# Two post-norm layers on Trainium2: the first attention unit's scores ahead of the value tile, key masks and output weight roundings on GpSimd, stacked keys sent first

## The chip, the cores and the metric

The kernel runs on all 8 cores of one Trainium2 chip, one program per core with no exchange between them. The metric is the device time in microseconds of the slowest core, and the median over runs is quoted. In what follows PE is TensorE, DVE is VectorE, ACT is ScalarE, POOL is GpSimd and SP is the queue that issues most DMAs.

## What is computed

A stack of four residual blocks, each followed by a layer norm, on 4 sequences of 256 tokens and 512 features: (1) causal attention with 32 query heads of 16 and 8 key/value heads, (2) a linear layer with weights dequantised from integer codes and block scales, (3) attention with 32 heads of 128 and an ALiBi-like bias, (4) a linear layer with ternary weights. Cut to the first block, which the change touches:

```python
q = (x @ Wq + bq).reshape(B, S, 32, 16);  k = (x @ Wk + bk).reshape(B, S, 8, 16);  v = (x @ Wv + bv)...
scores = einsum('bhqd,bhkd->bhqk', q, repeat(k, 4)) / sqrt(16)
p = softmax(where(causal, scores, -1e9))
x = layernorm(x + einsum('bhqk,bhkd->bhqd', p, repeat(v, 4)) @ Wo + bo)
```

## The kernel before, in words

Each core holds two 128-token tiles of one sequence, an earlier one and its own, and computes its own tile of the output. All products are made in float32r, a rounded 32-bit format: each operand is split into a high part (rounded) and a low part (the rest), and a product is three matmuls (helper `three`, L1107): high by high, high by low, low by high.

**Projections.** `project0` (L1123) makes six transposed tiles in the order of A_USES (k, q0 to q3, v), each in its own PSUM bank (A_BANK, L73), in two halves of the 512 input features. A tile's half is 6 matmuls. The loop at L1147 does all six first halves, then all six second halves. ACT writes the high part of k and of each q (`q_or_k`, L722), DVE the low part (L884), and then DVE takes v (L920). Tile q_i holds head i of each of the 8 groups, 16 rows for each group.

**Units.** The first attention has 16 units: unit n is group n % 8 with its 4 heads, for the own tile (n < 8, 256 keys) and then for the earlier tile (128 keys). A unit passes through `scores0` on PE (two halves of two heads, L1153), `unit_min` on DVE (two fused add-and-minimum operations for a half, L337), `unit_exp` on ACT (two exponentials for a half, L353), `unit_rec` on DVE (L362), `unit_norm` on POOL (L372), `unit_turn` on PE (transposes, L392), `part_hi` on ACT (L412), `part_lo` on DVE (L418) and `values0` on PE (L1176). The order in each engine's queue is written out by hand, with exponentials two units ahead of the transposed parts.

**Keys.** Scores of one group need k with the other groups' rows zeroed. For groups 0 and 1 the key is multiplied by a 0/1 column for high and low part (`direct_k` on ACT, L731, four operations of 256 columns) and the scores are `three` products. For the other groups the three terms are stacked along the contraction in `stacked`: high keys under high queries, low keys under high queries, high keys under low queries, in blocks of 32 rows, so that one matmul does all three. There the keys are masked by parity (`mask_k` on ACT, L726, and one POOL product, L656), and SP copies the pieces by DMA, five for each pair of groups (L618), after it has waited for all of q3, both masked high keys, the masked low key and two memsets (L609 to L612). Behind these, SP issues X, the biases, the second block's codes and scales, and the later weights.

**Values.** v is turned on PE behind unit 0's scores (L1243), and its high and low part are written into zeroed tiles Vzh and Vzl (L765, L929), which POOL zeroes at L658 and L659, behind the masking product.

**Output weights.** Wo is split in four pieces: high parts on ACT (`wo0_split_hi`, three at L758 ahead of unit 0's exponentials, the fourth at L786 in unit 5), low parts on POOL (`wo0_split_lo`, L557).

The order around the change on PE is:

```python
for part in range(X_PARTS):           # L1147: k, q0..q3, v
...
scores0(0)                            # L1240, waits for q3's low part and both halves of direct_k(0)
pe.wait_ge(a_read, a_use("v") + 1)    # then two transposes of v, scores0(1), scores0(2)
```

Of the kernel before, what the change touches and what calls it, by code (L numbers as in the profile page):

```python
# [26 lines left out]
P = 128  # L27
# [37 lines left out]
UNSTACKED = (0, 1)  # L65
STACK_ORDER = (1, 2, 3, 0)
# [6 lines left out]
A_BANK = [2, 3, 4, 5, 0, 6, 5]  # L73
# [3 lines left out]
def a_use(what):  # L77
    return A_USES.index(what)
# [41 lines left out]
def hold(eng, semaphore, count):  # L120

    eng.wait_ge(semaphore, count)
    eng.nop(nofuse=True)


def two_layers(nc, x_in, xt_in, first_in, w0_in, tables_in, qv_in, qs_in, wo0_in, bias_in, chunks_in, codes_in, out):
    root = ExitStack()
    with root:
# [3 lines left out]
        def sem(name):  # L132
            return root.enter_context(nc.semaphore(name))
# [89 lines left out]
        k_direct = [t[:].rearrange("p c t -> p (c t)").rearrange("p (r t) -> p r t", r=2) for t in (X1h, X1l)]  # L223
        parity = first[:, P + 6:P + 8]
# [42 lines left out]
        stack_loaded = [sem(f"stack_loaded{i}") for i in range(PAIRS)]  # L267
        stack_zeroed, k_hi_masked, k_lo_masked = sem("stack_zeroed"), sem("k_hi_masked"), sem("k_lo_masked")
# [303 lines left out]
        WO0_SLOTS = {2: 1, 4: 2, 6: 3}  # L572
# [21 lines left out]
        def _(sp):  # L594
# [51 lines left out]
        def _(pool):  # L646
            nc.gpsimd.memset(minus_half[:], -0.5).then_inc(consts_set, 1)
            nc.gpsimd.memset(stacked[:, PAIRS // 2:].bitcast(F32), 0.0).then_inc(stack_zeroed, 1)
            for i in W0_POOL:
                hold(pool, w0_hi, i + 1)  # L650
                part, tiles = w0_piece(i)
                nc.gpsimd.tensor_tensor(W0l[:, part, tiles], W0raw[:, part, tiles], W0h[:, part, tiles].bitcast(F32),
                                        ALU.subtract).then_inc(w0_lo_pool, 1)
            pool.wait_ge(first_loaded, 16)
            hold(pool, a_read, a_use("k") + 1)
            nc.gpsimd.tensor_tensor(terms_lo[:, KS], k_lo.bitcast(F32).unsqueeze(1).broadcast_to([P, 2, S]),  # L656
                                    parity.unsqueeze(2).broadcast_to([P, 2, S]), ALU.mult).then_inc(k_lo_masked, 1)
            nc.gpsimd.memset(Vzh[:].bitcast(F32), 0.0).then_inc(consts_set, 1)  # L658
            nc.gpsimd.memset(Vzl[:].bitcast(F32), 0.0).then_inc(consts_set, 1)  # L659
            unit_norm(pool, 0)  # L660
            wo0_split_lo(pool, 0)
            for n in range(FIRST1):
                if n == T_APPLY:
                    hold(pool, consts_set, 3)
                    norm_rstd(pool, LN["attn0", 0])
                if n + 1 < FIRST1 and n + 1 not in NORM_DVE:
                    unit_norm(pool, n + 1)
                if n in WO0_SLOTS:
                    wo0_split_lo(pool, WO0_SLOTS[n])
# [39 lines left out]
        def _(act):  # L709
# [21 lines left out]
            def direct_k(j, r):  # L731
                if r == 0:
                    act.wait_ge(a_hi, A_HI.index("k") + 1)
                else:
                    act.wait_ge(a_read, a_use("k") + 1)
                nc.scalar.activation(k_direct[j][:, r], (k_hi, k_lo)[r].bitcast(F32), ACT.Copy,
                                     scale=one_group[j]).then_inc(direct_ready, 1)
# [12 lines left out]
            for i in range(GRP):  # L750
                q_or_k(f"q{i}", terms_hi[:, 1 + i], first[:, P + i:P + i + 1])
                if i < 2:
                    direct_k(0, i)
                else:
# [9 lines left out]
            act.wait_ge(consts_set, 3)  # L764
# [5 lines left out]
            for n in range(FIRST1):  # L770
# [14 lines left out]
                if n == 5:  # L785
                    wo0_split_hi(act, 3)  # L786
# [77 lines left out]
        def _(v):  # L864
# [241 lines left out]
        def _(pe):  # L1106
# [40 lines left out]
            for part in range(X_PARTS):  # L1147
                project0("k", 0, part)
                for i in range(GRP):
                    project0(f"q{i}", i + 1, part)  # L1150
                project0("v", GRP + 1, part)

            def scores0(n):  # L1153
                g, t = n % NKV, ORDER[n // NKV]
                if n == 0:
                    pe.wait_ge(a_read, a_use("q3") + 1)
                if n < len(UNSTACKED):
                    pe.wait_ge(direct_ready, 2 * (n + 1))
                direct = n < NKV and g in UNSTACKED
                if not direct:  # L1160
                    pe.wait_ge(stack_loaded[g // 2], 16 * TERM_DMAS)
                cols = slice(t * P, (t + 1) * P)
                for half in range(2):
                    if n >= 2:
                        pe.wait_ge(scores_read, 2 * (n - 2) + half + 1)
                    for h in (2 * half, 2 * half + 1):
                        scores = score_bank(n, half)[:, (h % 2) * S:(h % 2 + 1) * S]
                        if direct:
                            last = three(scores, terms_hi[:, 1 + h, cols], terms_lo[:, 1 + h, cols], k_direct[g][:, 0],
                                         k_direct[g][:, 1], True, True)  # L1170
                        else:
                            last = nc.tensor.matmul(scores, stacked[:, g // 2, 1 + h, cols],  # L1172
                                                    stacked[:, g // 2, (g % 2) * (GRP + 1)], start=True, stop=True)
                    last.then_inc(scores_ready, 1)
# [65 lines left out]
            scores0(0)  # L1240
# [258 lines left out]
```

## Time and profile before

| | us |
|---|---|
| median of 3 runs | 198.08 (197.46 to 198.39) |
| profiled execution, device time | 198.29 |
| its span on the slowest core (core 4) | 196.5 |
| spans of the eight cores | 193.0 to 196.5 |
| PE, DVE, ACT, POOL busy on core 4 | 175.5, 159.3, 139.4, 106.6 |

The span runs from the first to the last instruction of a core; the device time holds some 1.8 us beside it. All times of rows are from the start of the core's span. A row of the timeline gives start, duration, engine, line, operation, output and inputs, count, and in brackets the idle time ahead of it with what ended that. The duration of a row of several instructions runs to the end of the last one. Starts of consecutive instructions lie closer than the durations, since the pipelines overlap.

### The profile page before, as it was taken

The page shows a single profiled execution, that of the slowest core. Times are in us where ns is not written, and L with a number is a line of the kernel's source. Part 1 is how long each engine was busy: PE and PEld are TensorE (multiplying, and loading weights), DVE is VectorE, ACT ScalarE, POOL GpSimd, SP SyncE. Part 2 cuts the span into 40 slices and gives each one's busy share as a digit, 9 for nine tenths or more (in the row PEclk, how much of TensorE's full clock was granted, in tenths as well). Part 3 has the DMA queues.
Part 4 walks back from the last instruction along what each step waited for, and adds up shares of the span by engine and source line. Part 5 has one row for each costly group of instructions (what it writes and reads, how often), then busy time and mean ns, then how long its engine had stood idle before and what let it go on. Part 6 is the DMA issues. An engine that isn't in the chain of part 4 may idle for free. (4 is left out here: it accounts for less than half of the span.)

```text
span 196.5 us, 3270 instructions; the slowest of 8 cores (193.0 to 196.5 us)
## 1 busy us (share of the span) xinstructions
PE 175.5 (89%) x987; PEld 146.5 (75%) x987; DVE 159.3 (81%) x410; ACT 139.4 (71%) x374; POOL 106.6 (54%) x78
## 2 busy tenths in 40 slices
PE   7698669999998796999998998999999999989960
PEld 5598558888775684787897996887888878866840
DVE  6365889988999858768969778999998999887473
ACT  2369999999999653453882677998897889874200
POOL 5058597897377822644261217376859485835001
PEclk9999999999999699999999999999999999999998
DMA  5890889999920004355554700845675835000001
GB/s 107 263 341 17 189 204 248 283 339 287 342 95 2 3 0 157 97 213 197 207 213 115 314 3 0 243 185 167 264 223 215 258 160 213 0 7 0 0 0 55
DMA packets 6722, 30.58 MB, mean 156 GB/s; under 512 B 944, under 2 KB 1968, under 8 KB 3760
## 3 DMA queue, kind: packets, MB, share of 16 engines
q1 hardware_dynamic: 6272, 29.90, 47.0%
q10 hardware_dynamic: 432, 0.46, 1.2%
q8 instruction: 8, 0.13, 0.3%
q14 instruction: 10, 0.08, 0.2%
HBM read 27.74 MB, written 0.26 MB: 143 GB/s over the span
## 5 line engine op out<-in xcount | busy, mean ns | idle before, releaser
L375 POOL TENSOR_TENSOR scores_sb<-scores_sb,rowrec 128x1024 f32<-128x1024 f32 (+1 forms) x22 | 37.5, 1705 | 39.2 <-DVE rowrec L365 30.3
L358 ACT ACTIVATE scores_sb<-scores_sb,rowmin 128x256 f32<-128x256 f32 (+1 forms) x96 | 44.8, 477 | 6.3 <-DVE rowmin L348 6.1
L539 DVE TENSOR_TENSOR Wl<-raw,Wh 128x512 fp32r<-128x512 f32 x54 | 48.1, 921 | 0.0
L546 POOL TENSOR_TENSOR Wl<-raw,Wh 128x512 fp32r<-128x512 f32 x26 | 38.9, 1510 | 13.7 <-ACT Wh L532 13.7
L532 ACT ACTIVATE Wh<-raw 128x512 fp32r<-128x512 f32 x80 | 44.8, 627 | 1.8 <-PE bank L1207 1.7
L348 DVE CUSTOM_DVE_ANT_0 scores_sb<-bank,tables 128x256 f32<-128x256 f32 (+1 forms) x96 | 31.7, 374 | 2.9 <-issue 1.2
L420 DVE TENSOR_TENSOR PTl<-bank,PTh 128x512 fp32r<-128x512 f32 x40 | 26.6, 682 | 2.2 <-ACT PTh L416 1.9
L408 PE MATMUL bank<-first,scores_sb 128*128 128x128 f32 x160 | 23.6, 279 | 3.5 <-POOL scores_sb L375 2.1
L416 ACT ACTIVATE PTh<-bank 128x512 fp32r<-128x512 f32 x40 | 23.2, 598 | 4.0 <-PE bank L408 3.9
L408 PEld LDWEIGHTS bank<-first,scores_sb 128*128 128x128 f32 x160 | 18.6, 142 | 8.3 <-POOL scores_sb L375 3.3
L358 ACT ACTIVATION_READ_ACCUMULATOR scores_sb<-scores_sb,rowmin 128x1 f32 x96 | 19.4, 203 | 0.0
L452 POOL TENSOR_TENSOR rstd<-vareps,minus_half 128x1 f32<-128x1 f32 x5 | 3.7, 740 | 20.6 <-DVE vareps L1099 13.3
L432 ACT ACTIVATE OTh<-bank 128x512 fp32r<-128x512 f32 x10 | 6.0, 595 | 9.9 <-PE bank L1353 8.1
L1109 PE MATMUL bank<-Wh,XTh 128*128 128x512 f32 x32 | 12.9, 402 | 0.1
L1111 PE MATMUL bank<-Wh,XTl 128*128 128x512 f32 x32 | 12.6, 394 | 0.0
L1110 PE MATMUL bank<-Wl,XTh 128*128 128x512 f32 x32 | 12.6, 394 | 0.0
L437 DVE TENSOR_TENSOR OTl<-bank,OTh 128x512 fp32r<-128x512 f32 x10 | 6.9, 689 | 6.2 <-ACT OTh L432 6.2
L1207 PE MATMUL bank<-Wh,OTh 128*128 128x512 f32 x40 | 11.6, 412 | 0.1
L1172 PE MATMUL bank<-stacked 128*128 128x256 f32 x56 | 10.1, 302 | 1.4 <-DMA stacked<-terms_hi 1.4
L1207 PE MATMUL bank<-Wl,OTh 128*128 128x512 f32 x40 | 11.1, 395 | 0.0
L1207 PE MATMUL bank<-Wh,OTl 128*128 128x512 f32 x40 | 11.0, 395 | 0.0
L1109 PE MATMUL bank<-KTh,QTh 128*128 128x256 f32 x32 | 9.5, 298 | 1.5 <-DVE KTl L518 0.8
(147 smaller groups left out, 422.2 us busy)
## 6 DMA issues: line engine op xcount, KB each, us to landing
raw<-chunks_in SPq DMA_DIRECT2D x20, 1024.0 KB, 5.9
W0raw<-w_in SPq DMA_DIRECT2D x5, 256.0 KB, 8.1
wo<-wo_in SPq DMA_DIRECT2D x1, 1024.0 KB, 10.8
qv<-q_vals_in SPq DMA_DIRECT2D x1, 1024.0 KB, 7.7
qs<-q_scales_in SPq DMA_DIRECT2D x1, 1024.0 KB, 10.6
stacked<-terms_hi SPq DMA_DIRECT2D x4, 192.0 KB, 4.0
scores_sb<-xt_in SPq DMA_DIRECT2D x2, 256.0 KB, 7.1
stacked<-terms_hi SPq DMA_DIRECT2D x4, 128.0 KB, 3.9
```

Source lines behind the costliest of these rows:

```text
L348: last = nc.vector.tensor_tensor_reduce(out=scores_sb[:, i, h, 0:w], in0=score_bank(n, half)[:, (h % 2) * S:(h % 2) * S + w], in1=table, s ...
L358: last = nc.scalar.activation(row, row, ACT.Exp, bias=rowmin[:, i, h:h + 1], scale=-1.0, accum_out=rowsum[:, i, h:h + 1])
L375: nc.gpsimd.tensor_tensor(view, view, scale, ALU.mult).then_inc(norm_done, 1)
L408: last = nc.tensor.transpose(turned_bank(p)[:, h * P:(h + 1) * P], scores_sb[:, n % SBUFS, h, part * P:(part + 1) * P], ident)
L416: nc.scalar.activation(PTh[:, p % PARTS, :], turned_bank(p)[:], ACT.Copy).then_inc(pt_hi, 1)
L420: nc.vector.tensor_tensor(PTl[:, p % PARTS, :], turned_bank(p)[:], PTh[:, p % PARTS, :].bitcast(F32), ALU.subtract).then_inc(pt_lo, 1)
L532: nc.scalar.activation(Wh[s][:, j, :], raw[(c - 2) % SLOTS][:, j, :], ACT.Copy).then_inc(w_hi, 1)
L539: nc.vector.tensor_tensor(Wl[s][:, j, :], raw[(c - 2) % SLOTS][:, j, :], Wh[s][:, j, :].bitcast(F32), ALU.subtract).then_inc(w_lo_dve, 1)
L546: nc.gpsimd.tensor_tensor(Wl[s][:, j, :], raw[(c - 2) % SLOTS][:, j, :], Wh[s][:, j, :].bitcast(F32), ALU.subtract).then_inc(w_lo_pool, 1)
L1109: nc.tensor.matmul(out_ap, lh, rh, start=start, stop=False)
L1110: nc.tensor.matmul(out_ap, lh, rl, start=False, stop=False)
L1207: done = nc.tensor.matmul(out_ap, (xh, xh, xl)[kind][:, c, :], (wh, wl, wh)[kind][:, c, :], start=(first and i == 0), stop=(last and i == ...
```

## The change

PE does the second halves of k and q0 to q3, then the scores of heads 0 and 1 of unit 0, then v's second half, then the scores of heads 2 and 3. Tile q3 moves from bank 0 to bank 7, since bank 0 takes unit 0's scores. `direct_k` becomes one POOL operation of 512 columns for each group, done ahead of and behind the masking product of the low key. The four high splits of Wo go to POOL. Vzh and part of Vzl are zeroed by POOL at the start, and the other 2048 columns of Vzl by four ACT copies of a zero tile. DVE does unit 0's first minimum ahead of taking v. On SP the masked keys of each pair go first, and the waits are spread. `add_bias(0, 0)` on POOL goes from unit 5 to unit 7.

```diff
-A_BANK = [2, 3, 4, 5, 0, 6, 5]
+A_BANK = [2, 3, 4, 5, 7, 6, 5]
...
+        padded_lo = Vzl[:].rearrange("p t c -> p (t c)")
...
-        def wo0_split_hi(act, k):
+        def wo0_split_hi(pool, k):
             if k == 0:
-                act.wait_ge(wo0_loaded, 16)
-            nc.scalar.activation(Wh[0][:, k, :], wo0[:, k, :], ACT.Copy).then_inc(wo0_hi, 1)
+                hold(pool, wo0_loaded, 16)
+            nc.gpsimd.tensor_copy(Wh[0][:, k, :], wo0[:, k, :]).then_inc(wo0_hi, 1)
...
-        WO0_SLOTS = {2: 1, 4: 2, 6: 3}
+        WO0_HI_AT = {1: 2, 3: 3}
+        WO0_LO_AT = {2: 1, 4: 2, 6: 3}
...
-            sp.wait_ge(a_read, a_use("q3") + 1)
-            sp.wait_ge(k_hi_masked, 2)
-            sp.wait_ge(k_lo_masked, 1)
-            sp.wait_ge(stack_zeroed, 2)
...
+            sp.wait_ge(stack_zeroed, 2)
+            sp.wait_ge(k_hi_masked, 2)
             for i in STACK_ORDER:
+                stack(i, 2, KS, terms_hi)
+                if i == STACK_ORDER[0]:
+                    sp.wait_ge(k_lo_masked, 1)
+                stack(i, 1, KS, terms_lo)
+                if i == STACK_ORDER[0]:
+                    sp.wait_ge(a_hi, A_HI.index("q3") + 1)
                 stack(i, 0, slice(0, GRP + 2), terms_hi)
                 stack(i, 1, QS, terms_hi)
-                stack(i, 1, KS, terms_lo)
+                if i == STACK_ORDER[0]:
+                    sp.wait_ge(a_read, a_use("q3") + 1)
                 stack(i, 2, QS, terms_lo)
-                stack(i, 2, KS, terms_hi)
...
         def _(pool):
+            nc.gpsimd.memset(stacked[:, PAIRS // 2:].bitcast(F32), 0.0).then_inc(stack_zeroed, 1)
+            nc.gpsimd.memset(padded_lo[:, ZERO_ACT * DM:].bitcast(F32), 0.0).then_inc(consts_set, 1)
+            nc.gpsimd.memset(Vzh[:].bitcast(F32), 0.0).then_inc(consts_set, 1)
             nc.gpsimd.memset(minus_half[:], -0.5).then_inc(consts_set, 1)
-            nc.gpsimd.memset(stacked[:, PAIRS // 2:].bitcast(F32), 0.0).then_inc(stack_zeroed, 1)
...
+            def direct_k(j):
+                nc.gpsimd.tensor_tensor(k_direct[j], XB[:, 0, :].rearrange("p (r t) -> p r t", r=2),
+                                        one_group[j].unsqueeze(2).broadcast_to([P, 2, S]),
+                                        ALU.mult).then_inc(direct_ready, 1)
+
             pool.wait_ge(first_loaded, 16)
             hold(pool, a_read, a_use("k") + 1)
+            direct_k(0)
             nc.gpsimd.tensor_tensor(terms_lo[:, KS], ...).then_inc(k_lo_masked, 1)
-            nc.gpsimd.memset(Vzh[:].bitcast(F32), 0.0).then_inc(consts_set, 1)
-            nc.gpsimd.memset(Vzl[:].bitcast(F32), 0.0).then_inc(consts_set, 1)
+            direct_k(1)
+            wo0_split_hi(pool, 0)
+            wo0_split_hi(pool, 1)
             unit_norm(pool, 0)
             wo0_split_lo(pool, 0)
...
+                if n in WO0_HI_AT:
+                    wo0_split_hi(pool, WO0_HI_AT[n])
...
-                if n == 5:
+                if n == 7:
                     add_bias(pool, 0, 0)
...
             act.dma_start(first[:], first_in).then_inc(first_loaded, 16)
+            act.wait_ge(zeros_set, 1)
+            for i in range(ZERO_ACT):
+                zero(i)
...
                 q_or_k(f"q{i}", terms_hi[:, 1 + i], first[:, P + i:P + i + 1])
                 if i < 2:
-                    direct_k(0, i)
-                else:
-                    mask_k(i - 2)
-            direct_k(1, 0)
-            direct_k(1, 1)
-            wo0_split_hi(act, 0)
-            wo0_split_hi(act, 1)
-            wo0_split_hi(act, 2)
+                    mask_k(i)
...
-                if n == 5:
-                    wo0_split_hi(act, 3)
...
+            v.wait_ge(tables_loaded, 16)
+            unit_min(v, 0, 0)
             v.wait_ge(a_full, a_use("v") + 1)
             nc.vector.tensor_scalar(VTf[:], banks[A_BANK[a_use("v")]][:, 0:S], ...).then_inc(a_read, 1)
-            v.wait_ge(tables_loaded, 16)
-            unit_min(v, 0, 0)
             unit_min(v, 0, 1)
...
-            def scores0(n):
+            def scores0(n, heads=range(GRP)):
...
-                if n == 0:
-                    pe.wait_ge(a_read, a_use("q3") + 1)
-                if n < len(UNSTACKED):
-                    pe.wait_ge(direct_ready, 2 * (n + 1))
+                if direct:
+                    pe.wait_ge(direct_ready, n + 1)
+                for h in heads:
+                    half = h // 2
+                    if n == 0:
+                        pe.wait_ge(a_read, a_use(f"q{h}") + 1)
...
+            project0("k", 0, 1)
+            project0("q0", 1, 1)
+            project0("q1", 2, 1)
+            project0("q2", 3, 1)
+            project0("q3", 4, 1)
+            scores0(0, (0, 1))
+            project0("v", GRP + 1, 1)
+            scores0(0, (2, 3))
             pe.wait_ge(first_loaded, 16)
             pe.wait_ge(a_read, a_use("v") + 1)
```

## Rows read from the trace of the kernel before

**Rows 1.** Span and mean granted TensorE clock of the last core

```profile
core 4: 196.5 us, clock 0.988
```

**Rows 2.** Busy time by engine in three stretches, core 4, last columns clock and DMA

```profile
14.00:25.00 11.00, 8.55 (x66) 7.71 (x66) 7.34 (x31) 10.13 (x31) 7.47 (x6) 1.00 0.46 116
25.00:43.00 18.00, 16.44 (x107) 13.99 (x107) 16.62 (x71) 18.00 (x63) 15.80 (x10) 1.00 0.99 267
43.00:65.00 22.00, 20.16 (x119) 15.93 (x117) 20.11 (x86) 21.44 (x82) 15.35 (x15) 1.00 0.54 180
```

**Rows 3.** Timeline of ACT, core 4, around unit 0

```profile
16.28 0.50 ACT L736 ACTIVATE X1h<-XB,first 128x256 fp32r<-128x256 f32 x1
...
18.20 0.91 ACT L736 ACTIVATE X1l<-XB,first 128x256 fp32r<-128x256 f32 x2
19.00 1.67 ACT L555 ACTIVATE Wh<-wo 128x512 fp32r<-128x512 f32 x3
20.56 0.51 ACT L358 ACTIVATE scores_sb<-scores_sb,rowmin 128x256 f32<-128x256 f32 x1
...
22.52 0.37 ACT L765 ACTIVATE Vzh<-bank 128x256 fp32r<-128x256 f32 x1
...
24.07 0.51 ACT L358 ACTIVATE scores_sb<-scores_sb,rowmin 128x256 f32<-128x256 f32 x1 [0.19 <-DVE rowmin L348]
```

**Rows 4.** Timeline of DVE, core 4

```profile
10.19 1.21 DVE L881 TENSOR_TENSOR W0l<-W0raw,W0h 128x512 fp32r<-128x512 f32 x1 [1.44 <-ACT W0h L719]
...
11.38 0.68 DVE L871 TENSOR_TENSOR XTl<-scores_sb,XTh 128x512 fp32r<-128x512 f32 x1
...
17.95 0.48 DVE L887 SCALAR_TENSOR_TENSOR terms_lo<-bank,first,terms_hi 128x256 fp32r<-128x256 f32 x1 [0.28 <-ACT terms_hi L724]
...
19.61 0.42 DVE L348 CUSTOM_DVE_ANT_0 scores_sb<-bank,tables 128x256 f32<-128x256 f32 x1 [0.78 <-issue]
...
21.27 0.42 DVE L348 CUSTOM_DVE_ANT_0 scores_sb<-bank,tables 128x256 f32<-128x256 f32 x1 [0.16 <-PE bank L1111]
...
22.66 0.18 DVE L365 RECIPROCAL rowrec<-rowsum 128x4 f32<-128x4 f32 x1 [0.62 <-ACT scores_sb L358]
```

**Rows 5.** Timeline of PE, core 4

```profile
17.05 0.40 PE L1128 MATMUL bank<-XTh,W0h 128*128 128x256 f32 x2
...
18.49 0.38 PE L1109 MATMUL bank<-X1h,terms_hi 128*128 128x256 f32 x1 [0.56 <-DVE terms_lo L887]
...
20.02 0.38 PE L1244 MATMUL bank<-first,Y 128*128 128x128 f32 x2
...
23.18 0.75 PE L1172 MATMUL bank<-stacked 128*128 128x256 f32 x4 [1.35 <-DMA stacked<-terms_hi]
```

**Rows 6.** Timeline of POOL, core 4

```profile
9.56 1.29 POOL L652 TENSOR_TENSOR W0l<-W0raw,W0h 128x512 fp32r<-128x512 f32 x1 [6.14 <-ACT W0h L719]
...
15.66 1.04 POOL L656 TENSOR_TENSOR terms_lo<-XB,first 128x512 fp32r<-128x512 f32 x1 [1.17 <-issue]
...
22.98 1.90 POOL L375 TENSOR_TENSOR scores_sb<-scores_sb,rowrec 128x1024 f32<-128x1024 f32 x1 [2.36 <-DVE rowrec L365]
24.84 1.29 POOL L559 TENSOR_TENSOR Wl<-wo,Wh 128x512 fp32r<-128x512 f32 x1
```

**Rows 7.** POOL groups by form: busy us, mean ns, idle before

```profile
L658 POOL MEMSET Vzh<- 128x2304 f32 x1 | 2.0, 2023 | 0.0
...
L704 POOL CAST codes_f<-codes_i 128x512 fp32r<-128x512 int8 x1 | 0.6, 610 | 0.0
```

**Rows 8.** Timeline of SP's queue, core 4, first two stacking transfers

```profile
18.46 1.25 SPq L615 DMA_DIRECT2D stacked<-terms_hi  x2
```

**Rows 9.** Timeline of DVE on core 0, first rounding of x

```profile
4.75 0.43 DVE L893 CAST XTh<-scores_sb 128x512 fp32r<-128x512 f32 x1
```

**Rows 10.** Two us behind unit 15's transposes, core 4, then core 1: busy, PE's clock third from last

```profile
66.20:68.20 2.00, 2.00 (x7) 1.65 (x6) 1.36 (x3) 1.43 (x3) 1.74 (x2) 0.50 0.04 8
...
65.20:67.20 2.00, 2.00 (x12) 1.69 (x11) 1.82 (x4) 1.55 (x4) 2.00 (x2) 1.00 0.03 8
```

More of the change, by code:

```diff
@@ L65 @@
 UNSTACKED = (0, 1)
+ZERO_ACT = 4
 STACK_ORDER = (1, 2, 3, 0)
@@ L267, in two_layers @@
         stack_loaded = [sem(f"stack_loaded{i}") for i in range(PAIRS)]
+        values_zeroed = sem("values_zeroed")
         stack_zeroed, k_hi_masked, k_lo_masked = sem("stack_zeroed"), sem("k_hi_masked"), sem("k_lo_masked")
@@ L667, in _ @@
                     unit_norm(pool, n + 1)
-                if n in WO0_SLOTS:
-                    wo0_split_lo(pool, WO0_SLOTS[n])
+                if n in WO0_HI_AT:
+                    wo0_split_hi(pool, WO0_HI_AT[n])
+                if n in WO0_LO_AT:
+                    wo0_split_lo(pool, WO0_LO_AT[n])
                 if n in WF_HI_AT:
                     wf_split_lo(pool, WF_HI_AT[n])
-                if n == 5:
+                if n == 7:
                     add_bias(pool, 0, 0)
@@ L729, in mask_k, with zero @@
                                      scale=parity[:, slot:slot + 1]).then_inc(k_hi_masked, 1)
-            def direct_k(j, r):
-                if r == 0:
-                    act.wait_ge(a_hi, A_HI.index("k") + 1)
-                else:
-                    act.wait_ge(a_read, a_use("k") + 1)
-                nc.scalar.activation(k_direct[j][:, r], (k_hi, k_lo)[r].bitcast(F32), ACT.Copy,
-                                     scale=one_group[j]).then_inc(direct_ready, 1)
+            def zero(i):
+                nc.scalar.activation(padded_lo[:, i * DM:(i + 1) * DM], OTh[:, 0].rearrange("p h q -> p (h q)")
+                                     .bitcast(F32), ACT.Copy).then_inc(values_zeroed, 1)
             load_w0(act, 0)
             act.dma_start(first[:], first_in).then_inc(first_loaded, 16)
+            act.wait_ge(zeros_set, 1)
+            for i in range(ZERO_ACT):
+                zero(i)
             for i in range(4):
@@ L763, in _ @@
             bank = a_wait("vt")
-            act.wait_ge(consts_set, 3)
+            act.wait_ge(consts_set, 2)
+            act.wait_ge(values_zeroed, ZERO_ACT)
             nc.scalar.activation(Vzh[:].rearrange("p t (g c) -> p t g c", c=STEP)[:, :, :, 0:HD0],
@@ L1146, in _ @@
             warm_up(WARM)
[L1147 to L1151, printed above, removed]
-            def scores0(n):
+            def scores0(n, heads=range(GRP)):
                 g, t = n % NKV, ORDER[n // NKV]
-                if n == 0:
-                    pe.wait_ge(a_read, a_use("q3") + 1)
-                if n < len(UNSTACKED):
-                    pe.wait_ge(direct_ready, 2 * (n + 1))
@@ L1159, in scores0 @@
                 direct = n < NKV and g in UNSTACKED
-                if not direct:
+                if direct:
+                    pe.wait_ge(direct_ready, n + 1)
+                else:
                     pe.wait_ge(stack_loaded[g // 2], 16 * TERM_DMAS)
                 cols = slice(t * P, (t + 1) * P)
-                for half in range(2):
-                    if n >= 2:
-                        pe.wait_ge(scores_read, 2 * (n - 2) + half + 1)
[L1166 to L1174, printed above, removed]
+                for h in heads:
+                    half = h // 2
+                    if n == 0:
+                        pe.wait_ge(a_read, a_use(f"q{h}") + 1)
+                    elif n >= 2 and h % 2 == 0:
+                        pe.wait_ge(scores_read, 2 * (n - 2) + half + 1)
+                    scores = score_bank(n, half)[:, (h % 2) * S:(h % 2 + 1) * S]
+                    if direct:
+                        last = three(scores, terms_hi[:, 1 + h, cols], terms_lo[:, 1 + h, cols], k_direct[g][:, 0],
+                                     k_direct[g][:, 1], True, True)
+                    else:
+                        last = nc.tensor.matmul(scores, stacked[:, g // 2, 1 + h, cols],
+                                                stacked[:, g // 2, (g % 2) * (GRP + 1)], start=True, stop=True)
+                    if h % 2 == 1:
+                        last.then_inc(scores_ready, 1)
@@ L1238, in linear0 @@
                     last.then_inc(ffn_done, 1)
-            scores0(0)
+            project0("k", 0, 0)
+            for i in range(GRP):
+                project0(f"q{i}", i + 1, 0)
+            project0("v", GRP + 1, 0)
+            project0("k", 0, 1)
[6 more added lines that the diff above has]
+            scores0(0, (2, 3))
             pe.wait_ge(first_loaded, 16)
```

1 line of the change is left out of this document (removed).

## The prediction

> **What bounds the kernel now.** I read the spans of the cores first. Core 4 ends last, at 196.5 us [rows 1], so the sum is made on core 4. Then the busy time by stretch [rows 2]: from 25 to 43 us ACT is busy for all 18.00 us, PE for 16.44, POOL for 15.80. That stretch is the first 6 units, and ACT alone sets their pace: 2.93 us for a unit, four exponentials in 1.96 (as unit 0's, from 20.56 to 22.52 [rows 3]) and two copies of transposed parts at 0.48. Up to 65 us it is still busy for 21.44 of 22.00. So what counts is when ACT begins the exponentials, and what else stands in its queue before 65 us. After that the chain of waits runs through norms and dense PE work, and from 30 us on no engine's wait ends on a DMA: nothing there has a time of its own, so an earlier end of the units should reach the end of the kernel.
>
> The timeline of ACT [rows 3] shows what stands ahead of unit 0's first exponential at 20.56: four key maskings for groups 0 and 1 (two of them in the last gaps of the projections, two from 18.20) and three splits of Wo from 19.00. It would seem that they hold the exponentials back by some 2.4 us. DVE's rows [rows 4] say otherwise: the first minimum starts at 19.61 and a half has two, 0.34 apart, so its row minima stand at 20.37, only 0.2 us ahead of that exponential. Freeing ACT alone gives 0.2 us here. The scores themselves are late: PE is through with q3 at 17.05, does v, waits until DVE has q3's low part, and starts the scores at 18.49 [rows 5]. The change acts on both, and only both together give the gain.
>
> **The change, part by part, on core 4.**
>
> Heads 0 and 1. They need q0 and q1 (DVE's low parts stand 0.76 apart; the last starts at 17.95 [rows 4], so q1's ends at 16.9) and the key of group 0. That is now one POOL product of 512 columns in place of the like product at 15.66, 1.04 long [rows 6]: ready at 16.70. PE takes the heads at 17.05, when q3 is through. From first matmul to first minimum it is 1.12 us now (18.49 to 19.61), so the minimum could start at 18.17. DVE is then still at q3's low part, some 0.13 us sooner than now because ACT no longer has a masking in front of q3; it is free at 18.3. Minima 18.3 to 19.05, exponentials from 19.1.
>
> Heads 2 and 3. v takes 0.72 us (six matmuls at 0.12), so they run from 18.49 to 19.21. DVE takes v (0.47) behind the first minima, then the second minima from 19.55 to 20.3; ACT ends unit 0 at 21.33, after four exponentials that take 1.96 us now (20.56 to 22.52). That is **1.19 us** earlier than 22.52.
>
> Behind them. v is now taken behind the first minima, which wait for heads 0 and 1; PE's transposes of v wait for that and start at 19.6 in place of 20.02, so unit 1's first minimum comes at 20.85 in place of 21.27 [rows 4]. DVE is in it until 21.55 and takes the reciprocal at 21.6 (now 22.66). ACT writes Vzh from 21.33 to 21.70, DVE Vzl until 22.1, then unit 1's second minima until 22.85. The exponentials that start at 24.07 now [rows 3] start at 22.9: **1.17 us** earlier. From there ACT goes on as before, one unit each 2.93 us.
>
> The stacked keys. Each DMA takes 0.63 to 0.65 us of SP's queue, two of them 1.25 from 18.46 [rows 8], and PE waits for the fifth until 23.18 [rows 5]. Now SP starts when the second high mask is done: it stands where a masking stood at 16.28 [rows 3], so at 16.85. The low mask is one POOL product later than now, at 17.7, then come four more DMAs and the fifth goes out at 19.7 instead of 21.1. Its 128 KB in place of 64 give back a little: unit 2 can start at 21.9 to 22.1. It is needed at 22.6, as DVE gets to unit 2 at 22.85. Without this part PE would be at 23.18 and would hold unit 2's exponentials by about 0.4 us, so it is worth that, inside the sum. X, biases and weights go out 1.3 us earlier, with nobody waiting.
>
> POOL. Added: two group products (2.1), four high splits; removed from this place: two memsets of 2.02 [rows 7]. A high split is a copy of 512 columns, fp32 to float32r, which no row shows. The nearest are the int8 conversion of the same size, 0.61 [rows 7], and the low split, 1.29, with two inputs [rows 6]. I take 0.8, nearer to the one-input row. POOL's queue is then free at 18.7 + 1.6 = 20.3 (21.3 at the upper end), ahead of unit 0's reciprocal at 21.6, so the norm starts at 21.9 instead of 22.98 either way. In the loop, norms are at 1.87, low splits at 1.26 and two high splits: from 21.9 to unit 6's norm that makes 7 x 1.87 + 3 x 1.26 + 2 x 0.8 (or 1.29) = 18.5 (19.5), while ACT needs 6 x 2.93 = 17.6 and the last norm 1.9 of its own. POOL keeps up, at most 0.3 us late, and the transposed part is wanted some 1.6 us after the norm can be done. Cost nothing; if POOL's operations became longer by more than a third, this cover would be gone.
>
> The zeroing. POOL's memsets now run on from 3.4 to 5.7 us; POOL's next work is at 9.56. The four ACT zero copies take some 2.1 us (0.52 each, as the splits) from 2.95, under ACT's wait for the first weights until 7.11. Cost nothing on core 4.
>
> ACT's fourth split of Wo, 0.53 us, leaves the full stretch in unit 5. PE is idle for 1.56 us in 25 to 43 [rows 2], 0.25 for a unit, and over units 6 and 7 can follow by 0.3 to 0.5: **0.4 us**. add_bias, q3's bank and DVE's order cost nothing: XB is read 12 us later, bank 7 has had its last warm-up, and the 0.47 for v is in the times above.
>
> **Sum.** 1.15 + 0.4 = 1.55 us. On the profiled execution that is a span of 195.0 and a time of 196.7 (from 196.5 and 198.29); the median shown is 0.2 lower, so 198.08 - 1.55 = **196.5 us**.
>
> **A rule against it.** DVE's split of 512 columns took 1.21 us at 10.19, and the like one at 11.38 took 0.68; the first ran while POOL ran from 9.56 to 10.85 [rows 4, 6]: the two got in each other's way. On core 0 DVE rounds the first half of x at 4.75 [rows 9], with POOL idle; now POOL's zeroing runs there until 5.7. If they exclude each other, x is rounded 1.0 us later where its data come early. The Trainium skill, page SBUF — State Buffer, section Who interferes with whom, states that casts in a two-port mode and GpSimd exclude one another for a whole instruction, whoever came first, while an operation with one SBUF input in no such mode doesn't wait. By that rule the unit 0 work, whose DVE operations read PSUM and one SBUF tile, is free of it and the early cast is not. Core 4 has its x only at 6.92 and is untouched by either.
>
> **The rivals.**
>
> *Lock at the start.* In an execution whose last core has its data early, 0.9 of the 1.55 us is lost: 197.4 us. For: the row of 10.19. Against: the late cores are those with late data. 0.08.
>
> *ACT's last split brings nothing, or little of the lead is kept.* PE is busy for 20.16 of 22.00 us in the third stretch; if PE sets the end of the units, only 0.9 to 1.15 remains: 197.1 us. 0.14.
>
> *POOL takes ACT's place*, or the first product comes late, so that PE, DVE and v stand behind unit 0: with copies at 1.8 and a lag of over 1.6 us in the loop, the lead is eaten: 198.1 us. Against: 15.80 of 18.00 busy with two like operations in it. 0.10.
>
> *The clock.* Behind PE's gap at unit 15, core 4 was granted 0.50 (1.2 GHz) and did 7 matmuls in 2 us, core 1 at the same place 1.00 (2.4 GHz) and 12 [rows 10]: core 4 lost 1.0 us or a little more. PE's gaps around units 0 to 2 move with this change. If the core that ends last falls to 1.2 GHz in them and again in the loop, for 2 us each or somewhat longer, it pays 2.0 to 3.0 us and ends at 198.5 to 199.5, **slower** than before; I put it at 199.3. It decides from the second fall on. For: two other cores show the fall of unit 15, core 7 a second one at 24. Against: no gap gets longer. 0.08.
>
> **How the numbers follow.** The forecast has 0.60. Its own range is 195.5 to 197.2. Below, the slowest core can be spared a fall of its clock (1.0): 195.3. Above, the range takes in the first three rivals: 198.2. What a measurement can tell from no change is 0.5%, 1.0 us, so faster means under 197.1: 0.60 x 0.93 plus nearly half of the second and a quarter of the first rival, 0.64. Slower than 199.07 is most of the clock rival and a little of POOL's, 0.08. The rest is 0.28.
>
> **What would show it.** Right: PE's first scores at 17.1 on a core like core 4, first exponential 1.4 us earlier, unit 1's second exponentials and unit 0's norm 1.1 to 1.2 earlier, PE on the stacks at about 22, unit 15's transposes 1.5 earlier, and the same distance at the end. Wrong: PE waiting for POOL ahead of heads 0 and 1, transposes waiting for norms in units 1 to 7, the lead shrinking between unit 8 and the end, or x rounded at 5.7 on the slowest core.

## The result and the profile after

In the first comparison the changed kernel took 0.989 [0.986, 0.9921] of the time before (in brackets the 95% interval); in two later ones 0.9919 [0.9891, 0.9946] and 0.9914 [0.9866, 0.9962]. On 198.08 us that is 2.2, 1.6 and 1.7 us less, where 1.55 was predicted: **faster**, by about the predicted amount. The median was 196.75 us. The profiled execution took 196.6 us, its last core, core 1, 194.8 (the ratios leave disturbed runs out, so they are given rather than medians from here on).

Spans by core of the profile after:

```profile
core 1: 194.8 us, clock 0.979
...
core 4: 193.8 us, clock 0.979
```

Core 4 can be laid beside core 4 of before, since PE is through with q3 at the same moment, 17.05. PE's timeline there:

```profile
17.05 0.28 PE L1118 MATMUL bank<-X1h,terms_hi 128*128 128x256 f32 x1
...
17.76 0.40 PE L1137 MATMUL bank<-XTh,W0h 128*128 128x256 f32 x2
...
18.47 0.28 PE L1118 MATMUL bank<-X1h,terms_hi 128*128 128x256 f32 x1
...
19.46 0.41 PE L1260 MATMUL bank<-first,Y 128*128 128x128 f32 x2
...
22.38 0.74 PE L1176 MATMUL bank<-stacked 128*128 128x256 f32 x4 [1.07 <-DMA stacked<-terms_lo]
```

Heads 0 and 1 start at 17.05 without a wait, v follows at 17.76, heads 2 and 3 at 18.47, v's transposes at 19.46 and not 20.02, and the stacks at 22.38 and not 23.18 [rows 5]. ACT's timeline of the same core:

```profile
16.30 0.51 ACT L746 ACTIVATE terms_hi<-XB,first 128x256 fp32r<-128x256 f32 x1
...
18.95 0.51 ACT L361 ACTIVATE scores_sb<-scores_sb,rowmin 128x256 f32<-128x256 f32 x1 [1.24 <-DVE rowmin L351]
...
21.30 0.36 ACT L776 ACTIVATE Vzh<-bank 128x256 fp32r<-128x256 f32 x1
...
22.83 0.51 ACT L361 ACTIVATE scores_sb<-scores_sb,rowmin 128x256 f32<-128x256 f32 x1 [0.19 <-DVE rowmin L351]
```

The second of the two high maskings still starts at 16.30; what stood behind it is gone, and ACT is idle for 1.24 us until DVE's minima. The first exponential comes at 18.95 (20.56 before), unit 1's second half at 22.83 (24.07 [rows 3]). DVE's timeline shows where the wait now lies:

```profile
17.20 1.03 DVE L896 SCALAR_TENSOR_TENSOR terms_lo<-bank,first,terms_hi 128x256 fp32r<-128x256 f32 x2 [0.28 <-ACT terms_hi L742]
18.15 0.41 DVE L351 CUSTOM_DVE_ANT_0 scores_sb<-bank,tables 128x256 f32<-128x256 f32 x1
...
20.74 0.42 DVE L351 CUSTOM_DVE_ANT_0 scores_sb<-bank,tables 128x256 f32<-128x256 f32 x1 [0.47 <-PE bank L1120]
...
21.43 0.17 DVE L368 RECIPROCAL rowrec<-rowsum 128x4 f32<-128x4 f32 x1
```

The first minimum starts as soon as DVE is through with q3's low part: the start of unit 0 is now bound by DVE's queue. POOL's timeline:

```profile
15.68 1.04 POOL L664 TENSOR_TENSOR X1h<-XB,first 128x512 fp32r<-128x512 f32 x1 [0.72 <-issue]
...
18.66 1.17 POOL L558 CAST Wh<-wo 128x512 fp32r<-128x512 f32 x2
21.75 1.89 POOL L378 TENSOR_TENSOR scores_sb<-scores_sb,rowrec 128x1024 f32<-128x1024 f32 x1 [1.92 <-DVE rowrec L368]
```

The product of group 0 takes 1.04 us, two high splits of Wo together 1.17, and POOL then stands for 1.92 us: its cover held. SP's queue:

```profile
16.89 0.75 SPq L614 DMA_DIRECT2D stacked<-terms_hi  x1
...
19.67 0.59 SPq L614 DMA_DIRECT2D stacked<-terms_lo  x1
```

The fifth stacking transfer goes out at 19.67, as predicted, but PE gets to the stacks only 2.7 us later. Before it was 2.1, to 23.18 from the first of the three transfers in this row of SP's queue, core 4:

```profile
21.11 1.92 SPq L615 DMA_DIRECT2D stacked<-terms_hi  x3
```

Two stretches of core 4, as long as the second and third of [rows 2] and each 1 us sooner, with the same columns:

```profile
24.00:42.00 18.00, 16.46 (x108) 13.99 (x107) 16.98 (x71) 18.00 (x63) 16.29 (x12) 1.00 0.93 263
42.00:64.00 22.00, 19.76 (x117) 15.71 (x115) 20.30 (x87) 20.87 (x79) 16.27 (x15) 1.00 0.54 185
```

ACT is still busy for all 18.00 us of the second: the same bound as before, entered sooner. In the third it is busy for 0.57 us less (21.44 before): the full stretch ends sooner by the fourth split.

**The whole way, measured from q3.** Cores start at different times, so I reckon each from the moment at which PE is through with q3 (17.05 on core 4 both times). These are the distances in us on clean cores, by which I mean cores whose granted clock held and on which the first scores came as early as the program's order lets them, read from the timelines of the kernels that the next section speaks of. "Linear" is PE's first matmul of the second block's linear layer, behind unit 15's transposes, "last" the eight transposes ahead of the final products. The row "wait by head" and the row "fourth split only" have one clean core each.

```
kernel                       first   first  unit 1,            linear   last
                             scores  exp    head 2    stacks            transposes
before                        1.44    3.52    7.04     6.15     48.97    169.7
after (3 profiles)            0.00    1.91    5.79     5.34     47.46    168.2
scores first only             0.00    3.52    7.04     6.14     48.97    169.7
other moves, old wait         1.25    3.18    6.70     5.7-6.2  48.35    169.0
other moves, wait by head     0.71    2.54    6.06     5.57     47.70    168.4
fourth split only             1.45    3.52    7.04     6.25     48.69    169.4
after, old transfer order     0.00    1.91    5.79     5.95     48.06    168.8
after, Vzl behind minima      0.00    1.91    5.50     5.32     47.45    168.2
```

So the change gives 1.25 us up to unit 1 and 1.5 at the linear part, and all of it is still there at the last transposes. Behind them some 0.2 us is given back: to the end of the span it is 8.39 us on average over the eight cores of before, and 8.60, 8.53 and 8.58 in the three profiles of after. On core 4 the way from the last transposes to the issue of the output DMA is the same in both, so the difference lies behind that issue. It goes with the order of the transfers (8.42 in the changed kernel with the old order); why is open.

Not every core gains that much. On 8 of the 24 cores of the three profiles of after, PE starts the first scores 0.10 to 0.65 us late. Where it is 0.26 us or more it reaches the linear part at +48.1 to +48.7. PE's timeline of core 6 of after, with q3 done at 15.56, and POOL's:

```profile
16.21 0.39 PE L1118 MATMUL bank<-X1h,terms_hi 128*128 128x256 f32 x1 [0.49 <-POOL X1h L664]
```

```profile
13.87 1.29 POOL L661 TENSOR_TENSOR W0l<-W0raw,W0h 128x512 fp32r<-128x512 f32 x1 [5.33 <-ACT W0h L737]
15.11 1.05 POOL L664 TENSOR_TENSOR X1h<-XB,first 128x512 fp32r<-128x512 f32 x1
```

POOL rounds the last piece of the first weights right ahead of the key product, which so ends at 16.16, behind q3; on core 4 it ends 0.33 us ahead of q3.

The gain shows on the profiles' last cores, too: core 4 of before began its last transposes at 188.18, core 1 of after at 186.26. PE's timelines, before and after:

```profile
188.18 1.16 PE L1420 MATMUL bank<-first,Y 128*128 128x128 f32 x8 [0.52 <-DVE Y L1075]
```

```profile
186.26 1.16 PE L1436 MATMUL bank<-first,Y 128*128 128x128 f32 x8 [0.52 <-DVE Y L1084]
```

That is 1.9 us sooner although q3 was done 0.9 later there (17.96): the rest is a fall of PE's clock at unit 15 that core 4 of before had [rows 10] and core 1 of after had not. A core that shows it is about 1.4 us behind at the last transposes (171.1 from q3 instead of 169.7).

### The profile page after: what moved, and what is told of

It is laid out like the page before. It is cut to its first block and busy times, and to the rows that moved or that the text cites. A ratio compares the mean times of both kernels' runs of the same rounds, so it can differ in the third digit from the quotient of the medians.

```text
span 194.8 us, 3273 instructions; the slowest of 8 cores (192.1 to 194.8 us)
## 1 busy us (share of the span) xinstructions
PE 174.2 (89%) x987; PEld 145.5 (75%) x987; DVE 158.5 (81%) x410; ACT 138.7 (71%) x370; POOL 108.8 (56%) x84
## 5 line engine op out<-in xcount | busy, mean ns | idle before, releaser
L542 DVE TENSOR_TENSOR Wl<-raw,Wh 128x512 fp32r<-128x512 f32 x54 | 48.1, 921 | 0.0
L411 PE MATMUL bank<-first,scores_sb 128*128 128x128 f32 x160 | 23.1, 275 | 3.0 <-POOL scores_sb L378 1.5
L455 POOL TENSOR_TENSOR rstd<-vareps,minus_half 128x1 f32<-128x1 f32 x5 | 3.7, 739 | 19.6 <-DVE vareps L1108 13.3
```

Of the source, the lines that this page charges most:

```text
L411: last = nc.tensor.transpose(turned_bank(p)[:, h * P:(h + 1) * P], scores_sb[:, n % SBUFS, h, part * P:(part + 1) * P], ident)
L542: nc.vector.tensor_tensor(Wl[s][:, j, :], raw[(c - 2) % SLOTS][:, j, :], Wh[s][:, j, :].bitcast(F32), ALU.subtract).then_inc(w_lo_dve, 1)
```

## The experiments

**The changed kernel again.** Twice, as a yardstick.

> The changed kernel again, as the yardstick of this group. Measured from the moment PE is through with q3: first exponential 1.9 us, unit 0's norm 4.7, unit 1's second exponentials 5.8, end of PE's dense work 168.2 (before: 3.5, 5.95, 7.05, 169.7) on cores whose clock does not fall. My theory says 1.5 us of the gain is that shift and the rest of the measured ratio is which cores fell to 1.2 GHz and when their data came; then this run's ratio lies between 0.988 and 0.994. The rival, that the change also makes the clock fall less or the start earlier, asks for a ratio near 0.985 and for fewer than three cores with a fall.

Measured 0.9919 [0.9891, 0.9946]; the distances of the table.

> The changed kernel once more, as the yardstick of this group. From the end of TensorE's projections of q3 it should again reach the exponential of unit 1 head 1 at +5.8, the linear part's first work at +47.45 and the last fold at +168.2 on cores whose clock holds; ratio to the kernel before 0.989 to 0.992. Theory: no core loses TensorE's clock in units 0 to 3 (so far none of 40 cores of such kernels). Rival: that was luck, and one or more of the 8 cores show it here.

Measured 0.9914 [0.9866, 0.9962]; no core lost its clock in units 0 to 3.

**Scores first, nothing else.** The kernel before with PE's new order, the waits by head, q3's bank 7 and DVE's first minima ahead of v:

```
-            scores0(0)
...
+            project0("q3", 4, 1)
+            scores0(0, (0, 1))
+            project0("v", GRP + 1, 1)
+            scores0(0, (2, 3))
```

> The kernel before with only PE's order changed (heads 0 and 1 ahead of v, q3 in bank 7, DVE's first minimum ahead of v); key maskings and Wo splits stay on ACT. Theory (both parts are needed): the minima come 1.3 to 1.6 us earlier, but ACT's queue is full until 3.5 us after q3, so the first exponential stays at 3.5 and the gain is 0 to 0.2 us. Rival (the late scores alone were the cause): first exponential at 1.9 and the whole 1.2 us of the gain.

Measured 1.0017 [0.9992, 1.0042]: nothing. PE starts the scores 1.44 us sooner, and the first exponential stays at +3.52. ACT's timeline of core 2, whose q3 is done at 17.21, shows the cover:

```profile
18.38 0.91 ACT L736 ACTIVATE X1l<-XB,first 128x256 fp32r<-128x256 f32 x2
19.18 1.67 ACT L555 ACTIVATE Wh<-wo 128x512 fp32r<-128x512 f32 x3
20.75 0.50 ACT L358 ACTIVATE scores_sb<-scores_sb,rowmin 128x256 f32<-128x256 f32 x1
```

The maskings and splits run without a gap into the exponential.

**Everything but the order of the scores.** The changed kernel with PE's and DVE's order of before, the waits by head kept:

```
-            scores0(0, (0, 1))
-            project0("v", GRP + 1, 1)
-            scores0(0, (2, 3))
+            for part in range(X_PARTS):
...
+                project0("v", GRP + 1, part)
+            scores0(0)
```

> The changed kernel with the old order on PE and DVE; maskings and splits on GpSimd, transfers early. Theory: ACT is free early but the row minima stand at 3.3 us after q3, so the first exponential moves from 3.5 to 3.3 and unit 1's second exponentials by 0.2 to 0.3; with ACT's fourth split gone the gain is 0.4 to 0.6 us. Rival (ACT's queue alone was the cause): first exponential at 2.0 and a gain of 1.2 us or more.

Measured 0.9995 [0.9954, 1.0036], and yet the clean core is 1.27 us sooner at the linear part: first scores +0.71, unit 1's second half 0.98 sooner. That was more than I had expected, and the ratio less. The second most likely comes from the clock: 7 of the 8 cores are granted 0.50 for some us in units 0 to 3, and they are at the linear part 0.4 to 2.1 us behind the one that isn't. PE's pause ahead of the stacks is 1.87 to 2.17 us on these seven and 1.62 on the eighth. The first called for the next kernel.

**The same with the old wait.** One wait more, that of unit 0's scores for the low part of q3:

```
+                if n == 0:
+                    pe.wait_ge(a_read, a_use("q3") + 1)
```

> ScalarE's key products, weight roundings and the order of the transfers as in the changed kernel, but unit 0's scores where they were and with their old wait, for the low part of q3. Theory (that wait, not TensorE's order, held the first scores, so freeing ScalarE alone gives as little as was predicted, 0.2 us): first scores at +1.3 to +1.45 after q3's projections, first exponential at +3.2 to +3.4, that of unit 1 head 1 at +6.7 to +7.0. Rival (the freed ScalarE hands q3 over so early that the wait costs nothing): first scores +0.7, first exponential +2.5 and unit 1 head 1 +6.1, as in the kernel that has the moves and the waits by head.

One execution, of 197.42 us: first scores +1.25, first exponential +3.18, unit 1's second half +6.70. Timeline of ACT on core 4, with q3 done at 17.96:

```profile
17.62 1.02 ACT L742 ACTIVATE terms_hi<-bank,first 128x256 fp32r<-128x256 f32 x2
21.14 0.51 ACT L361 ACTIVATE scores_sb<-scores_sb,rowmin 128x256 f32<-128x256 f32 x1 [2.50 <-DVE rowmin L351]
```

ACT is idle for 2.50 us, and the first exponential gains only 0.34. So up to unit 1's second half freeing ACT alone is worth 0.34 us, the wait by head a further 0.64, and PE's order, with DVE's, the last 0.27.

**ACT's fourth split of Wo alone.** The kernel before with that one operation on POOL in unit 3:

```
+                if n == 3:
+                    wo0_split_hi_pool(pool, 3)
...
-                if n == 5:
-                    wo0_split_hi(act, 3)
```

> The kernel before with only the fourth high split of Wo moved from ACT in unit 5 to GpSimd in unit 3. My prediction took 0.4 us for it; the two traces suggest 0.25. Theory: up to unit 5 nothing moves, PE's first product behind unit 15 comes 0.2 to 0.4 us earlier after q3 (before 49.0 to 49.2), and so does the end. Rival (PE sets the end of the units): 0 to 0.1.

Measured 1.0002 [0.9965, 1.004]; on the clean core the linear part comes 0.28 us sooner. In the table the way from unit 1 to the linear part is 41.93 us before and 41.67 in the changed kernel: 0.26.

**The changed kernel with the old order of the transfers.** SP waits for q3's low part and both masks and sends as before:

```
-                stack(i, 2, KS, terms_hi)
...
+                stack(i, 1, KS, terms_lo)
...
+                stack(i, 2, KS, terms_hi)
```

> The changed kernel with SP's old order of stacking transfers and its old waits. Theory: PE starts on the stacks 6.1 us after q3 as before instead of 5.4, DVE's minima of unit 2 come 0.6 to 0.7 us later, ACT waits some 0.3 to 0.5 us ahead of unit 2's exponentials, and the end is 0.3 to 0.5 us later. Rival (hidden): the same time within 0.1 us from q3 to the end.

Measured 1.0003 [0.9958, 1.0047]. The stacks come at +5.95 instead of +5.34, and the linear part 0.6 later. PE's timeline of core 3 (q3 done at 18.14):

```profile
24.08 0.74 PE L1172 MATMUL bank<-stacked 128*128 128x256 f32 x4 [1.68 <-DMA stacked<-terms_hi]
```

The distances leave a gain of 0.9 us, of which the ratio shows nothing; its interval ends at 0.9958, 0.8 us. The profile's last core had a fall of its clock in units 0 to 3 and one at unit 15. Whether that is all of the difference stays open.

**The low values behind the minima.** DVE makes Vzl after unit 1's second minima (with the zeroing of Vzh moved as in the next kernel):

```
+            unit_min(v, 1, 1)
...
-            unit_min(v, 1, 1)
```

> The changed kernel with Vzh zeroed later (as in the run above of that name) and DVE's low part of the values behind unit 1's second minima. It is an attempt at a faster kernel: ACT waits 0.19 us for these minima, and the low values are read 6 us later. Theory: unit 1's second exponentials start 0.2 to 0.3 us earlier, ACT keeps all of it, and the end comes 0.2 us earlier from q3 on: not to be told from the changed kernel by the time, but by the trace. Rival (unit 2's stacks then hold ACT): the lead is lost at unit 2, 0 us.

Measured 0.9883 [0.9845, 0.992]. Unit 1's second half comes 0.29 us sooner, the linear part at the same +47.45. The lead is lost at unit 2, whose first exponential comes at +6.80 in both kernels. ACT's timeline of core 0 (q3 done at 15.34) and DVE's show that the stacked keys hold it:

```profile
22.14 0.51 ACT L361 ACTIVATE scores_sb<-scores_sb,rowmin 128x256 f32<-128x256 f32 x1 [0.22 <-DVE rowmin L351]
```

```profile
21.33 0.42 DVE L351 CUSTOM_DVE_ANT_0 scores_sb<-bank,tables 128x256 f32<-128x256 f32 x1 [0.39 <-PE bank L1177]
```

In the changed kernel the stacks come just in time, then, with nothing to spare.

**The zeroing on POOL, moved away.** Vzh is zeroed behind POOL's first split of W0, and POOL is idle while DVE rounds x:

```
-            nc.gpsimd.memset(Vzh[:].bitcast(F32), 0.0)
...
+                if i == W0_POOL[0]:
+                    nc.gpsimd.memset(Vzh[:].bitcast(F32), 0.0)
```

> The changed kernel with Vzh zeroed behind GpSimd's first low split of the projection weights instead of at the start. Theory (lock at the start, 0.7 us on cores whose x comes before 5.3 us, without effect on the last core): the first rounding of x takes 0.43 us on every core again, q3 is through 0.3 to 0.5 us earlier on the early cores, and the time is the same within 0.2 us. Rival (the lock reaches the end): 0.5 us faster or more.

Measured 0.9827 [0.977, 0.9884], which looked like another 1.3 us. I ran it again beside the changed kernel:

> The changed kernel with GpSimd's zeroing of the high halves of V moved behind its casts of the first weights, once more, next to the changed kernel. Theory (the zeroing holds VectorE's cast of x at the start, by about 0.7 us on the cores that start early, and some of that reaches the end): cast of x 0.43 on every core, last core through with q3 at 16.6 where the changed kernel has 17.3 to 18, ratio 0.983 to 0.986, so 0.5 us or more below the changed kernel in the same group. Rival (the first result was scatter of the start: the latest cores wait for their own transfers): ratio as the changed kernel's, 0.989 to 0.992.

Measured 0.9905 [0.9861, 0.9948] against 0.9914 [0.9866, 0.9962] of the changed kernel: not to be told apart. The theory that the lock is worth 0.5 us or more at the end finds no support, and the first result was most likely scatter. DVE's timelines say why. On core 2 of the changed kernel x is there early, and the rounding is held; on core 1, the last one, x comes when POOL has long been done:

```profile
4.75 1.14 DVE L902 CAST XTh<-scores_sb 128x512 fp32r<-128x512 f32 x1
```

```profile
7.44 0.43 DVE L902 CAST XTh<-scores_sb 128x512 fp32r<-128x512 f32 x1 [2.73 <-DMA scores_sb<-xt_in]
```

In two of the three profiles of after the core that ends last is one with late data, and what an early core loses doesn't count. In the third it is core 6, with its x at 4.75: the rounding took 1.17 us there, PE started the first scores 0.61 us late, and its clock fell at unit 15. It ended at 194.5, the next core, with late data, at 194.4, so all this cost 0.1 us.

**The zeroing made longer.** One more memset of POOL, 2048 columns, on a tile that is written later:

```
+            nc.gpsimd.memset(PTh[:].bitcast(F32), 0.0)
             nc.gpsimd.memset(Vzh[:].bitcast(F32), 0.0)
```

> The changed kernel with 2048 more columns zeroed on GpSimd ahead of Vzh, so that zeroing lasts to 7.4 us; PTh, which is overwritten later, is the tile. Theory: the first rounding of x ends at 7.4 to 7.7 on every core whose x came earlier, PE's projections start there at 8.0 or later in place of 5.9 to 6.6, q3 is through at 16.2 or later, and the slowest core, which had it at 17 to 18, pays 0 to 0.5 us. Rival (no lock, the 1.14 us roundings were late data): roundings stay at 0.43 us and nothing moves.

Measured 1.008 [1.0049, 1.011]: slower than before. Core 2, the last one, POOL and DVE:

```profile
3.58 1.81 POOL L656 MEMSET PTh<- 128x2048 f32 x1
5.33 2.03 POOL L657 MEMSET Vzh<- 128x2304 f32 x1
...
7.43 1.36 POOL L662 TENSOR_TENSOR W0l<-W0raw,W0h 128x512 fp32r<-128x512 f32 x1
```

```profile
4.75 2.92 DVE L903 CAST XTh<-scores_sb 128x512 fp32r<-128x512 f32 x1
7.70 1.64 DVE L881 TENSOR_TENSOR XTl<-scores_sb,XTh 128x512 fp32r<-128x512 f32 x1
```

The cast, 0.43 us by itself, is held through both memsets, and the low part behind it takes 1.64 instead of 0.69. Cores 5 and 7 show the same; on core 0 the cast got in between the two memsets and took 0.93. Here seven cores are through with q3 only at 18.1 to 19.6, and the start does reach the end. The change stays just short of this.

**The gap ahead of unit 15, filled.** The kernel of the moved zeroing with four matmuls of 512 columns on finished data in unit 14; their result is not used, and the reference has no such work:

```
+                    pe.wait_ge(scores_read, 2 * FIRST1)
+                    for _ in range(4):
+                        nc.tensor.matmul(banks[3][:], OTh[:, 0, 0, :], OTh[:, 0], start=True, stop=True)
```

> As e5_again, with four matmuls of 128x512 on finished data put into TensorE's idle time in unit 14, their result unused; this is work that the reference has not. Theory (TensorE's clock falls at unit 15 on some cores since it stands still for over a microsecond before it, and this costs 1.35 us at the last fold): no core of 8 at granted 0.50 there, all of them at +168.2 to +168.3 at the last fold, ratio 0.3 to 0.6 % below that of e5_again. Rival 1 (the fall has another cause, such as the load of all cores together): falls on 2 to 4 cores as before, ratio as e5_again's. Rival 2 (the matmuls stand in the way): the linear part's first work at +48.0 or later, ratio 0.3 % above.

Measured 0.9898 [0.9854, 0.9942], not to be told from 0.9905. But no core lost its clock at unit 15. PE's timeline of core 6, first in the kernel without the filler, then with it:

```profile
62.46 1.12 PE L411 MATMUL bank<-first,scores_sb 128*128 128x128 f32 x4 [1.22 <-DVE scores_sb L384]
63.23 2.06 PE L1213 MATMUL bank<-Wh,X1h 128*128 128x512 f32 x4
```

```profile
61.26 1.18 PE L1277 MATMUL bank<-OTh 128*128 128x512 f32 x4
62.74 0.66 PE L411 MATMUL bank<-first,scores_sb 128*128 128x128 f32 x4 [0.30 <-DVE scores_sb L384]
63.15 1.18 PE L1213 MATMUL bank<-Wh,X1h 128*128 128x512 f32 x4
```

Four matmuls take 2.06 us at 1.2 GHz behind the idle 1.22, and 1.18 at 2.4 GHz behind the filler. All eight cores held their clock, where the other thirteen profiles have 36 falls on 104 cores at this place: at that rate eight held clocks would come about 3 times in 100. The three profiles with the same moved zeroing have 5 on 24, and at that rate it would be 15 times in 100. So the filler may well be the cause, and one profile doesn't prove it. The last core was simply one that started late (q3 at 19.27), and core 1 fell at another place, behind 2.07 us in which PE stood for the stacked keys.

## Why the prediction was right, and where it wasn't

**The sum** was 1.55 us; from q3 to the last transposes, the clean cores gain 1.5. That the two agree so well is in part luck: the first term was 0.1 too small and the second 0.14 too large, and some 0.2 us is given back behind the last transposes. A clean core gains 1.0 to 1.3 us to the end of its span (which comes at +177.9 on the one clean core of before and at +176.6 to +176.9 after). The 1.6 to 2.2 us of the ratios are more, though two of the three intervals reach down to 1.1 us and less; which cores lose their clock and when data come is not in the sum, and no run separates that share.

**Units 0 and 1.** Each step came within 0.2 us of the forecast: first exponential 18.95 (19.1), ACT through with unit 0 at 21.30 (21.33), v's transposes at 19.46 (19.6), the reciprocal at 21.43 (21.6), unit 0's norm at 21.75 (21.9), unit 1's second exponentials at 22.83 (22.9). The term was put at 1.15 and is 1.24.

**The fourth split** was put at 0.4 and is 0.26: this term was over-sized. ACT's idle time between 42 and 64 us grew instead.

**The stacks** came at 22.38, not at 21.9 to 22.1: SP's issues ran as forecast, and the way of the data to PE took 0.6 us longer than before. The last transfer has twice as many bytes, but no run shows that this is why; that it would "give back a little" was too little. It cost nothing, as ACT stays busy, but there is no room left, as the kernel with the low values behind the minima shows. What the earlier transfers are worth was put at 0.4 and is 0.6.

**"Freeing ACT alone gives 0.2 us"** holds, with 0.34. The sentence behind it, that **only both together give the gain**, fails. It took the scores' order on PE and their wait for q3's low part as one thing. They are two: with ACT freed and the wait made by head, 0.98 of the 1.24 us are there, with v still ahead of the scores. PE's order is worth 0.27 on top of it, and nothing while ACT's queue is full.

**POOL** had room in the loop: a high split takes 0.61 us, the lower of the two bounds, and not 0.8. That POOL costs nothing at the start holds on core 4 and fails elsewhere. PE waiting for POOL ahead of heads 0 and 1, which the prediction names as a sign of being wrong, shows on 8 of the 24 cores of after. The product's time was taken from core 4 alone; where the last weights land late, POOL's rounding of them stands right ahead of it. Such a core gains about 0.9 us to the linear part against the cores of before whose scores were late too (+49.1 to +49.3), and not 1.5. One of them was a last core, at a cost of 0.1 us.

**The rule** on shared ports. The rounding of x took 1.14 us beside POOL's memset and 0.43 without: the trace agrees with the Trainium skill, page SBUF — State Buffer, section Who interferes with whom, as it was weighed. The rival on it (0.08) asks for a last core with early data. One of three profiles has that, and its loss all but vanished beside the late cores. It came true when the zeroing was made 1.8 us longer.

**The clock** was where the forecast lacked a term. It had only a loss for it. In units 0 to 3 the kernel before, scores first only, both kernels with the old order of PE and the fourth split alone have 19 falls on 40 cores, the nine other profiles 2 on 72. What decides is only in part known. The start of the exponentials doesn't: 26 of the 72 cores have it at +2.1 or later, and one of them fell. The pause ahead of the stacks does in part: all ten cores on which PE stood there for 1.87 us or more fell, and 11 of the other 102. The rival's claim that PE's gaps move was right, its sign wrong: the pause for the stacks is 1.1 us on a core like core 4, not 1.35. The kernel before has only 1 of 8 there, though, so in its own profile there was little to gain; what this adds to the measured 1.6 to 2.2 us can't be told from scatter.

## What to carry to other kernels

Where two engines both arrive late at the same point, list every wait of the consumer by itself, the semaphore's threshold too: here a wait for the last of four tiles, where the first would do, held more than the order of the work did. An engine shift that ends in a stretch bound by one engine is kept to the end, and one behind it is worth only what that engine idles less. Weigh a collision at the start by whether the cores that it hits are the ones that come last, and measure a start effect twice before believing it. A cover read from one core holds for that core: look at the same wait on the other seven.

## What the runs showed of the hardware

- A cast of DVE (fp32 to float32r, 128x512) that started inside POOL's memsets was held through two of them that stood back to back on three cores (2.92, 2.92 and 2.83 us instead of 0.43) and through one on a fourth (0.93), where the second memset then took 2.31 us instead of 2.03. The memsets only write. The subtraction behind it, with two SBUF inputs, took 1.64 us instead of 0.69 beside a POOL operation that reads SBUF, as the Trainium skill, page SBUF — State Buffer, section Who interferes with whom, has it.
- PE's clock fell at two places only, in units 0 to 3 and at unit 15, each time on some cores and not on others with the same program, and at unit 15 on none of the eight cores of the one profile in which PE had work in its pause. In units 0 to 3 the length of the pause alone doesn't decide: in the kernel with the moves and the old wait one core fell with pauses of 0.97 and 0.80 us, another held its clock with one of 1.72.
- POOL copies 128x512 from fp32 to float32r in 0.61 us, half of its two-input operation of that size (1.29).
